# Attention with a feed-forward block: in the first batch the context product of key tile 7 goes behind the next slot's scores of key tile 1

### Which function is being tuned?

```python
# attention
x = layernorm(x_in)
q = einsum('bsd,hpd->bhsp', x, q_w) + q_b        # k, v alike
scores = einsum('bhqp,bhkp->bhqk', q, k) / sqrt(64)
attn = softmax(scores, axis=2)                   # over the queries q
ctx = einsum('bhqk,bhkp->bqhp', attn, v)
x1 = x_in + layernorm(concat(ctx) @ l_w.T + l_b)
# feed-forward with a token shift
y = layernorm(x1); y_prev = shift y by one token
xr, xk = mix of y and y_prev by mu_r, mu_k
out = x1 + layernorm(sigmoid(xr @ W_r.T) * (relu(xk @ W_k.T)**2 @ W_v.T))
```

### What was edited?

It acts in the eight thin slots alone. On TensorE the order in the last quarter of a slot is product 6, scores of the next slot's key tile 1, product 7, in place of product 6, product 7, scores. On ScalarE the exponential of that key tile's first head goes in front of the copy of the context and its store.

```diff
@@ ScalarE, slot
                 exps_ahead(s, 8)
                 if s.first:
                     act.wait_ge(wv_rows_dma, 128)
+                if s.thin:
+                    exp_head(s.i + 1, 1, 0)
                 keep_context(s.i)
                 if s.more:
                     store_context(s.i, s.b, s.p)
                 if s.w and not s.thin:
                     high_w(s.i + 2)
-                if s.more:
+                if s.more and not s.thin:
                     exp_head(s.i + 1, 1, 0)
@@ TensorE, slot
                     weighted(s.i, 2 * g)
+                    behind = s.thin and g == 3
+                    if behind:
+                        scores_ahead(s, 2 * g + 3)
                     weighted(s.i, 2 * g + 1)
-                    scores_ahead(s, 2 * g + 3)
+                    if not behind:
+                        scores_ahead(s, 2 * g + 3)
                     side_work(s)
```

### What does the profiler show before the change?

One profiled execution on the slowest core, in us unless ns is written; L12 is line 12 of the kernel. 1 busy time (PEld: TensorE's weight loads), 2 busy tenths in 40 slices (PEclk: granted clock), 3 DMA queues, 4 the chain that ended last, 5 costly groups with the idle time before them and its releaser, 6 DMA issues.

```text
span 2761.7 us, 50939 instructions
## 1 busy us (share of the span) xinstructions
PE 2671.3 (97%) x18056; PEld 1682.4 (61%) x18056; DVE 2029.2 (73%) x3378; ACT 1746.8 (63%) x3055; POOL 940.8 (34%) x1481
## 2 busy tenths in 40 slices
PE   7998889999999999999999999999999999999987
PEld 5554546666666666666666666666666666655557
DVE  5666657777777777777777777777777777667758
ACT  3666566666666666666666666666666666666643
POOL 2222223333333333333333333333333333333327
PEclk9999999999999999999999999999999999999998
DMA  8445435545645545555655555554654654543440
GB/s 220 127 113 142 126 108 166 167 134 141 170 134 148 163 132 150 163 139 144 163 139 143 165 143 138 167 143 139 162 145 139 170 146 121 150 132 95 128 166 22
DMA packets 409501, 393.68 MB, mean 143 GB/s; under 512 B 38944, under 2 KB 365984, under 8 KB 409248
## 3 DMA queue, kind: packets, MB, share of 16 engines
q1 hardware_dynamic: 335248, 350.11, 46.2%
q10 hardware_dynamic: 74000, 40.33, 5.0%
HBM read 140.39 MB, written 108.00 MB: 90 GB/s over the span
## 4 chain that ended last, share of the span: by engine, by line
PE 87%; DVE 4%; DMA 4%; issue 2%; POOL 2%; SPq 0%; ACT 0%; ACTq 0%; POOLq 0%; DVEq 0%
PE context L1447 32%; PE score L1437 26%; PE side L1414 18%; PE side L1383 6%; PE context L1383 4%; DVE neg_max L1082 1%; DMA v_pair<-v_scr 1%; DMA w<-w 1%; DVE c_out L1031 1%; DMA v_scr<-e_ring 1%; PE side L1389 1%; POOL w L631 1%; PE context L1462 0%; SPq L430 0%; DVE stats L1035 0%
## 5 line engine op out<-in xcount | busy, mean ns | idle before, releaser
L840 ACT ACTIVATE e_ring<-score,neg_max 128x1024 f32<-128x1024 f32 x1024 | 1140.6, 1114 | 757.8 <-DVE neg_max L1082 748.6
L1082 DVE TENSOR_REDUCE neg_max<-score 128x1 f32<-128x1024 f32 x1024 | 1222.1, 1217 | 505.2 <-PE score L1437 504.7
L1447 PE MATMUL context<-e_ring,v_scaled 128*64 128x512 f32 x4096 | 942.2, 602 | 13.7 <-POOL v_scaled L663 13.6
L1437 PE MATMUL score<-q,k_own 64*128 64x512 f32 x3072 | 832.1, 402 | 30.9 <-ACT e_ring L840 30.9
L1437 PE MATMUL score<-q,k_moved 64*128 64x512 f32 x3072 | 832.3, 402 | 2.8 <-ACT e_ring L840 2.2
L1437 PEld LDWEIGHTS score<-q,k_own 64*128 64x128 f32 x3072 | 541.4, 185 | 288.8 <-ACT e_ring L840 227.1
L1447 PEld LDWEIGHTS context<-e_ring,v_scaled 128*64 128x64 f32 x4096 | 273.1, 137 | 549.7 <-issue 489.3
L1437 PEld LDWEIGHTS score<-q,k_moved 64*128 64x128 f32 x3072 | 541.4, 185 | 68.4 <-ACT e_ring L840 13.4
L663 POOL TENSOR_TENSOR v_scaled<-v_pair,e_inv 128x128 f32<-128x128 f32 x512 | 202.5, 400 | 1001.7 <-DVE e_inv L1086 959.5
L1414 PE MATMUL side<-xt,w 64*128 64x512 f32 x3024 | 507.3, 389 | 7.6 <-DMA w<-w 4.0
L1414 PEld LDWEIGHTS side<-xt,w 64*128 64x128 f32 x3024 | 398.7, 185 | 63.1 <-DMA w<-w 6.7
(11 more groups left out here) (217 smaller groups left out, 2962.7 us busy)
## 6 DMA issues: line engine op xcount, KB each, us to landing
k_moved<-k_own SPq DMA_DIRECT2D x256, 256.0 KB, 3.6
w<-w SPq DMA_DIRECT2D x126, 320.0 KB, 4.9
v_pair<-v_scr SPq DMA_DIRECT2D x63, 512.0 KB, 5.8
c_scr<-c_out ACTq DMA_DIRECT2D x63, 512.0 KB, 3.5
c_low_scr<-c_out SPq DMA_DIRECT2D x63, 512.0 KB, 3.4
c_in<-c_scr SPq DMA_DIRECT2D x56, 512.0 KB, 3.9
c_in<-c_low_scr SPq DMA_DIRECT2D x56, 512.0 KB, 4.9
v_scr<-v_out SPq DMA_DIRECT2D x104, 256.0 KB, 2.3
```

What stands on the lines that cost most here:

```text
L840: act.activation(e_ring[:, (2 * kt + h) % (2 * E_KEYS), :], score[h][:, :], ACT.Exp, bias=neg_max[:, kt % 2, h:h + 1], accum_out=e_sum[:, ...
L1082: dve.reduce_max(neg_max[:, kt % 2, h:h + 1], score[h][:, :], AX.X, negate=True).then_inc(max_done, 1)
L1437: mm = pe.matmul(score[h][:, halves(c)], k[rows, kp, keys], q_tile(qp, par, c)[rows, :], start=term == 0, stop=term == 2)
L1447: mm = pe.matmul(context[head_rows(h), halves(c)], v_scaled[:, kt % E_KEYS, head_rows(h)], e_ring[:, (2 * kt + h) % (2 * E_KEYS), halves(c ...
```

### How fast was the old version?

| | |
|---|---|
| time, median of three | 2763.1 us |
| profiled execution | 2763.66 us, span 2761.7 us |
| granted TensorE clock, mean | 0.989 |
| PE busy | 2671.3 us (97%) |
| DVE busy | 2029.2 us (73%) |
| ACT busy | 1746.8 us (63%) |
| POOL busy | 940.8 us (34%) |
| store of the context's high half, c_scr<-c_out | 63 issues of 512 KB, median 3.5 us to landing |
| transfer w<-w | 126 issues of 320 KB, median 4.9 us to landing |

### What happened to the run time?

| | before | after |
|---|---|---|
| time, median of 12 runs each | 2761.78 us (2758.17 to 2764.66) | 2768.9 us (2765.44 to 2775.53) |
| profiled execution, span | 2763.66 us, 2761.7 us | 2768.53 us, 2766.1 us |
| step from one first side product to the next, mean of six | 39.71 us | 40.38 us |
| PE idle before scores, for ScalarE, 49 to 372 us | 24.0 us | 22.3 us |
| PE idle for w<-w, 49 to 372 us | 4.0 us, six times | 5.0 us, six times |

A forecast was written before the change was run, and what follows sets the result against it. The prediction took first-batch boundaries to be bound by a chain of other engines ending in w's transfer, not by TensorE. Eight boundaries x (0.05 us order + 0.6 us store) = +5.2 us gave 2768.3 us, range 2762 to 2774.

The forecast's parts named there:

- The boundary is bound by the chain that ends in w's transfer, not by TensorE.: First-batch slot boundary: other engines' chain ends in w<-w's transfer, for which the first side product waited 0.53 us.
- Scores and maxima come forward, the first maximum by 1.15 us.: Key tile 1: first head's scores start near 204.0 instead of 205.7 us; VectorE loses its 1.15 us idle.
- The gain is given back whole: Context copy ends near 208.95 us, so VectorE's low half cannot start before 209.0 (208.95 before); the 1.15 us is lost.
- The order costs 0.05 us a boundary.: Chain up to w at each first-batch boundary: the changed order lengthens it by 0.05 us.
- The store leaves 2.1 us later and about half of it falls into a hole of the DMA engines.: High half's 512 KB store takes 1.8 us; the hole takes 0.9 to 1.1, some 0.7 stays in front of w.
- 0.05 + 0.6 us at eight boundaries, +5.2 us, 2768 us.: Whole first batch: order plus store delay at eight boundaries, the eighth waiting for v, giving 2768.3 us.
- Chances: 52% for a change within 0.2%, 42% for slower by more.: Whole kernel's time: within 0.2% 52%, slower by over 0.2% 42%, faster by over 0.2% 6%.
- The strongest way to be wrong, a hole that swallows the store.: First-batch boundaries: the DMA hole takes the whole store, w lands as before, time 2763 us; no chance of its own.

### Why the prediction held, and which of its terms did not: the gain was given back, and a late store pushed w

The main cause: the copy of the context's high half ends 2.3 us later, its 512 KB store therefore runs together with the writes of the low half and of v, and the transfer of w issued behind them lands later at each boundary of the first batch, where TensorE needs it. A slot is measured here from the first side product that uses w to the next slot's; this step grew by 0.67 us in the mean (0.37 to 0.84). With the old order and only the store issued as late, the kernel took 2766.61 us against 2762.2 us and the step grew from 39.71 to 40.37 us; in the changed kernel it is 40.38 us. With the new order and only that store moved behind w's transfer, a 16 KB one in its place, the kernel took 2762.56 us.

- *The boundary is bound by the chain that ends in w's transfer, not by TensorE.* Right. TensorE's idle time before the scores fell from 24.0 to 22.3 us over the first batch, its waits for w grew from 4.0 to 5.0 us, and the kernel was slower.
- *Scores and maxima come forward, the first maximum by 1.15 us.* Right: 1.23 us, counted from the slot's first side product, and VectorE's idle time before it went.
- *The gain is given back whole, since the copy of the context now stands behind product 7 and an exponential, and the low half of the context waits for the copy.* Right: VectorE's 1.15 us of idle before the maximum turned into 1.38 us before the low half. The copy was released by product 7, though, and not by the exponential, which the sum had last by 0.1 us.
- *The order costs 0.05 us a boundary.* Too small by itself. The low half starts 0.22 us later, since product 7 behind the scores took 1.94 us where I had 1.8, and the copy began at 28.82 us of the slot where my sum had 28.6. With the store out of the way the order costs 0.28 us a step. In the changed kernel only 0.04 us of it reaches w's issue, because GpSimd's low half of w took 1.55 us there for 1.73. This was luck: with the new order and the store out of the way the same instruction took 1.81 us. It goes with who starts first. In the changed kernel GpSimd starts 0.01 us ahead of VectorE (214.73 and 214.74 us), and VectorE's 256-column subtraction takes 1.81 us where the next one takes 0.41 us; in the other two kernels VectorE had started first. The Trainium skill, page "SBUF — State Buffer", section "SBUF: two separate sides", has a VectorE instruction with two SBUF inputs and a GpSimd instruction that reads SBUF share one pair of ports as a lock that the first to start holds to its end; the 1.81 us beside 0.41 us agree with it.
- *The store leaves 2.1 us later and about half of it falls into a hole of the DMA engines.* Right: 2.3 us later. The engines are full again about 1.0 us earlier than before, which is the part that found room, of 1.8 to 1.9 us for 512 KB at 275 to 290 GB/s. What is left is 0.8 to 0.9 us, as it is by the prediction's own 1.8 us and its hole of 0.9 to 1.1 us (0.7 to 0.9), while its sum took 0.6; at the boundary read closely 0.70 us was lost, 0.18 us in the issue and 0.52 us in the transfer. Issued at 28.7 us of the slot the store cost nothing; at 29.8 us it cost 0.66 us a step. The Trainium skill, page "DMA: Bandwidth & Descriptors", section "Issuing engines are not separate DMA queues", says that transfers issued by different engines run on the same 16 DMA engines and interleave. The runs agree: this store goes through ScalarE's queue, w through SyncE's, and w took 0.5 us longer to land.
- *0.05 + 0.6 us at eight boundaries, +5.2 us, 2768 us.* Measured: 0.67 us a step and 7.1 us between the medians (5.0 to 9.4 us by the interval). The trace puts 6.2 us on the first batch. Of that, 0.72 us was there before the first boundary, where the two programs are still alike: the granted clock at 60 to 62 us was 0.50 in this execution and 0.70 in that of the kernel before, and the 24 side products there took 4.17 us for 3.02. It leaves 5.5 us for the eight; the last, which waits for v, lost 0.80 us. The rest of the median's difference I cannot place. The two shares do not add: store alone 0.66, order alone 0.28, both 0.67 us. GpSimd's low half of w, 0.25 us shorter with both than with the order alone, is about the difference (0.66 + 0.28 - 0.25 = 0.69 us), which is worked out from the traces and not tested by a run of its own. So the total came out near partly by luck: the order's term was too small, and a shorter instruction that the sum did not have made up for it.
- *Chances: 52% for a change within 0.2%, 42% for slower by more.* The forecast of 5.2 us lies on that border (0.19%). Measured were 0.26%, with an interval of 0.18 to 0.34%.
- *The strongest way to be wrong, a hole that swallows the store.* The hole exists, but the copy comes too late for it. With the old order and the store issued 1.1 us later than before, not 2.3 us, the kernel took 2759.42 us against 2760.54 us.

### What carries over to other kernels?

When an order is changed to fill one engine's idle time, look at what the displaced instruction releases: here a copy released a 512 KB store, and moving the copy moved the store from nearly idle DMA engines into a burst that ends in a transfer the bottleneck waits for. Draw the DMA share by windows of 1 us around the wait and see in which hole each transfer lies; the time that a transfer may slip for nothing is set by that hole (here 1.1 us cost nothing and 2.3 us cost 0.66 us a slot). And an experiment that removes an issue from an engine's stream changes that stream too: put a tiny one in its place.

### What did the runs show of the hardware that was not expected?

- The length of TensorE's wait did not alone tell whether the granted clock fell behind it. In the changed kernel with the high half's store moved to the next slot and nothing in its place, TensorE waited 2.1 to 3.5 us for w at the first six boundaries, and each time 24 side products took 4.4 to 5.5 us for 3.0; at the one read closely the clock went from 1.00 to 0.50. In the changed kernel with the store made twice, they took 3.06 us behind a wait of 2.09 us and 4.49 us behind one of 1.99 us. In the changed kernel itself TensorE waited 0.4 to 1.3 us at the first six boundaries, and the products took 3.0 us. So a transfer that landed 0.5 us sooner came with a slower kernel: 1.0044 of before, against 1.0026.
- A DMA issue placed behind an activation that it does not wait for is not held to that activation's end: with the old order and the store behind the first exponential it left 0.01 us after that exponential's start (210.19 and 210.18 us). Where it waits for the activation before it, it holds the next one back: 0.50 us between the copy and the exponential with 512 KB, 0.46 us with 16 KB.
